# Shared transposes of both row tiles, and a new listing of every engine's steps

### What is the reference?

```python
x = x + conv_layer(layernorm(x))          # w_in, 4 taps, silu, gate, w_out
h1 = layernorm(layernorm(x)) * w + b
q = h1 @ wq + bq; k = h1 @ wk + bk; v = h1 @ wv + bv      # 16 heads of 128
q, k = rope(q), rope(k)
scores = q @ k.T / sqrt(128)              # masked: a row sees the keys up to its own position
probs = softmax(scores)                   # float32
h = x + (probs @ v) @ wo + bo
x = h + moe(layernorm(h))                 # 4 experts, the best 2 of each row
```

### Which lines change?

The own rows are stored in the order of blocks 4, 5, 6, 7, 3, 2, 1, 0, so the long tile comes first. Rows of block 4 don't see the keys of blocks 5 to 7, rows of block 5 not those of 6 and 7, and so on: their normalised probabilities there are zeros. GpSimd's norm_short is now 4 instructions instead of one (128, 96, 64 and 32 rows of 128 columns), and three of them write the short tile's probabilities of key blocks 1, 2 and 3 over those zeros, in the long tile's columns of key blocks 7, 6 and 5. T then turns 4, 1 and 4 blocks, 9 a head, and p_hi and p_lo split 512, 128 and 512 columns where it was 512, 512 and 384. U reads the key blocks from the new places. Its products of key blocks 0 to 4 keep their widths (512, 448, 384, 320, 256 columns); those of key blocks 5, 6 and 7 were 256 columns and are 192, 128 and 64. The mask grows from 1,024 to 1,536 columns. The hand-set times are replaced by a list of all steps in a new order (in the form step.index.pair), for the convolution too.

```diff
@@ -36,6 +36,11 @@
 HALVES = SEQ // HALF
 KB = SEQ // P
 OWN = P // CORES_PER_BATCH
+EARLY = KB // 2
+
+
+BLOCKS = (4, 5, 6, 7, 3, 2, 1, 0)
+LONG, SHORT = 0, 1
 ROWS = KB * OWN
 RT = ROWS // P
 SCALE = float(HD) ** -0.5
 
-CONV_AT = {
...
-PAIR_START = 959.21
-PAIR_PERIOD = 26.98
-PAIR_AT = {
-    "norm_short": [[24.31, 42.89], [40.34, 55.69], [43.02, 55.85]],
-    "T": [[-5.71, -0.8, 3.79, 13.03, 18.01, 20.85], [2.9, 3.96, 7.96, 14.81, 19.54, 25.61], [3.45, 7.97, 12.71, 18.17, 21.88, 26.17]],
-    "p_hi": [[0.11, 3.66, 10.86, 16.73, 20.7, 22.17], [2.77, 10.17, 14.92, 20.06, 23.92, 27.06], [9.1, 13.3, 21.38, 24.03, 25.1, 26.51]],
...
+LISTING = """
+stat.0.0 aggr.0.0 eps.0.0 power.0.0 norm.0.0 turn.0.0 x_hi.0.0 x_lo.0.0 in.0.0 wi_lo.0.0 stat.0.1 in.1.0
...
+r_lo.0.4 u_lo.0.2 T.0.3 swap.1.4 proj.2.4 p_hi.0.3 cos.1.4 sin.1.4 S.2.3 swap.2.4 p_lo.0.3 vo_lo.0.2 add.1.4
+S.3.3 max.2.3 T.1.3 sin.2.4 U.1.2 r_hi.1.4 max.3.3 exp.2.3 cos.2.4 vo_lo.1.2 exp.3.3 add.2.4 norm_short.0.3
+p_hi.1.3 r_lo.1.4 r_hi.2.4 recip.1.3 r_lo.2.4 norm_long.1.3 proj.3.4 u_hi.1.2 p_lo.1.3 T.2.3 u_lo.1.2 swap.3.4
...
+ORDER = [(op, int(k), int(u)) for op, k, u in (step.split(".") for step in LISTING.split())]
...
@@ -219,7 +217,7 @@
 
         self.weights = Weights(nc, sb, sem, t)
         self.ident = sb("ident", [P, P])
-        self.mask = sb("mask", [P, SEQ])
+        self.mask = sb("mask", [P, SEQ + HALF])
         self.rope = sb("rope", [P, 2, SEQ])
         self.rope_own = sb("rope_own", [P, 2, ROWS])
         self.bias = sb("bias", [P, 3, HEADS])
+
+
+def tile_of(g):
+
+    return (SHORT, LONG)[g]
 
 
 def conv_layer(nc, sh, t, ctx, room):
...
@@ -567,13 +570,14 @@
                 if g == 0:
                     pe.wait_ge(const_loaded, 16 * len(constants))
                 for r in range(TG):
-                    ins = nc.tensor.matmul(ps_t[r * OWN:(r + 1) * OWN, 0, 0:D], pick[:], xs[g][:, r, :], start=True, stop=True)
+                    at = OWN * BLOCKS[tile_of(g) * TG:].index(g * TG + r)
+                    ins = nc.tensor.matmul(ps_t[at:at + OWN, 0, 0:D], pick[:], xs[g][:, r, :], start=True, stop=True)
                 ins.then_inc(picked, 1)
             elif op == "own_turn":
@@ -649,8 +653,8 @@
 
     prob = [[sb(f"prob_{n}{j}", [P, w]) for n, w in (("long", SEQ), ("short", HALF))] for j in range(2)]
 
-    both = [[sb(f"both_{part}{i}", [P, KB // 2, 2, ROWS], F32R) for part in "hl"] for i in range(2)]
-    late = [[sb(f"late_{part}{i}", [P, KB // 2, 2, P], F32R) for part in "hl"] for i in range(2)]
+    slots = [[sb(f"slots_{part}{i}", [P, EARLY, 2, ROWS], F32R) for part in "hl"] for i in range(2)]
+    middle = [[sb(f"middle_{part}{i}", [P, 2, P], F32R) for part in "hl"] for i in range(2)]
     mixed = [sb(f"mixed_{part}", [P, DC, 2 * ROWS], F32R) for part in "hl"]
     value = [sb(f"value_{part}", [P, 2, ROWS], F32R) for part in "hl"]
     nmax, rsum, rinv = sb("nmax", [P, 4]), sb("rsum", [P, 4]), sb("rinv", [P, 4])
@@ -701,20 +705,32 @@
 
 
 
-    seen = 2 * OWN
-
     def turned_probs(part, p, j, c):
+
         if c == 0:
-            return late[p % 2][part][:, :, j, :]
+            return slots[p % 2][part][:, :, j, 0:P]
         if c == 1:
-            return both[p % 2][part][:, 0:2, j, :]
-        return both[p % 2][part][:, 2:4, j, seen:ROWS]
+            return middle[p % 2][part][:, j, :]
+        return slots[p % 2][part][:, :, j, P:ROWS]
 
     def turned_psum(c):
-        if c == 0:
-            return ps_t[:].rearrange("p (b q) -> p b q", q=P)
-        blocks = ps_t[:].rearrange("p (b q) -> p b q", q=ROWS)
-        return blocks if c == 1 else blocks[:, :, seen:ROWS]
+        if c == 1:
+            return ps_t[:, 0:P]
+        return ps_t[:].rearrange("p (b q) -> p b q", q=P)
+
+    def to_turn(j, c):
+
+        long, short = ([prob[j][which][:, b * P:(b + 1) * P] for b in range(n)] for which, n in ((LONG, KB), (SHORT, EARLY)))
+        return (long[0:EARLY], [long[EARLY]], [short[0]] + [long[KB - b] for b in range(1, EARLY)])[c]
+
+    def weighed(part, p, b):
+
+        if b < EARLY:
+            return slots[p % 2][part][:, b, :, 0:ROWS - b * OWN], slice(0, ROWS - b * OWN)
+        if b == EARLY:
+            return middle[p % 2][part][:], slice(0, P)
+        first = (b - EARLY) * OWN
+        return slots[p % 2][part][:, KB - b, :, P + first:ROWS], slice(first, P)
 
     def sync(sp):
@@ -735,11 +751,19 @@
                 pool.wait_ge(swapped, 6 * p + k + 1)
                 r, n = piece(k)[1], width(piece(k)[1])
                 nc.gpsimd.tensor_tensor(swp[:, k % 2, 0:n], swp[:, k % 2, 0:n], table(1, r), ALU.mult).then_inc(sin_done, 1)
-            elif op in ("norm_long", "norm_short"):
-                short, done = ((0, long_normed), (1, short_normed))[op == "norm_short"]
+            elif op == "norm_long":
                 pool.wait_ge(recip_done, 2 * p + k + 1)
-                nc.gpsimd.tensor_scalar(prob[k][short][:], prob[k][short][:], rinv[:, 2 * k + short:2 * k + short + 1], 1.0,
-                                        ALU.mult, ALU.mult).then_inc(done, 1)
+                nc.gpsimd.tensor_scalar(prob[k][LONG][:], prob[k][LONG][:], rinv[:, 2 * k:2 * k + 1], 1.0,
+                                        ALU.mult, ALU.mult).then_inc(long_normed, 1)
+            elif op == "norm_short":
+
+                pool.wait_ge(long_normed, 2 * p + k + 1)
+                for b in range(EARLY):
+                    n, cols = P - b * OWN, slice(b * P, (b + 1) * P)
+                    to = prob[k][LONG][0:n, (KB - b) * P:(KB - b + 1) * P] if b else prob[k][SHORT][:, cols]
+                    ins = nc.gpsimd.tensor_scalar(to, prob[k][SHORT][0:n, cols], rinv[0:n, 2 * k + 1:2 * k + 2], 1.0,
+                                                  ALU.mult, ALU.mult)
+                ins.then_inc(short_normed, 1)
             elif op == "qk_hi":
 
                 wait(pool, proj_done, 6 * (p - 1))
@@ -891,16 +915,13 @@
             elif op == "T":
                 j, c = k // 3, k % 3
                 pe.wait_ge(long_normed, 2 * p + j + 1)
-                if c:
+                if c == 2:
                     pe.wait_ge(short_normed, 2 * p + j + 1)
                 if p + k == 0:
                     pe.wait_ge(sh.gate_out, 2 * IB)
                 wait(pe, p_lo, 6 * p + k)
-                blocks = range(KB // 2, KB) if c == 0 else range(2 * c - 2, 2 * c)
-                parts = [(0, b) for b in blocks] if c == 0 else [(short, b) for b in blocks for short in (1, 0)]
-                for at, (short, b) in enumerate(parts):
-                    ins = nc.tensor.transpose(ps_t[:, at * P:(at + 1) * P], prob[j][short][:, b * P:(b + 1) * P],
-                                              sh.ident[:])
+                for at, block in enumerate(to_turn(j, c)):
+                    ins = nc.tensor.transpose(ps_t[:, at * P:(at + 1) * P], block, sh.ident[:])
                 ins.then_inc(t_done, 1)
             elif op == "U":
 
@@ -911,10 +932,9 @@
                 ring_free(pe, op, k, p)
                 out = ring(op, k, p).rearrange("p (j q) -> p j q", j=2)
                 for b in range(KB):
-                    first = b * OWN if b < KB // 2 else P
                     for n, (x, y) in enumerate(WHOLE):
-                        probs = both[p % 2][y][:, b, :, first:ROWS] if b < KB // 2 else late[p % 2][y][:, b - KB // 2]
-                        ins = nc.tensor.matmul(out[:, :, first:ROWS], sh.tok[x][:, b, k * P:(k + 1) * P], probs,
+                        probs, cols = weighed(y, p, b)
+                        ins = nc.tensor.matmul(out[:, :, cols], sh.tok[x][:, b, k * P:(k + 1) * P], probs,
                                                start=(b + n == 0), stop=(b == KB - 1 and n == 2))
                 ins.then_inc(u_done, 1)
             elif op == "V":
@@ -1297,9 +1317,10 @@
     cores = []
     for core in range(CORES):
         batch, part = divmod(core, CORES_PER_BATCH)
-        own = (np.arange(KB)[:, None] * P + part * OWN + np.arange(OWN)[None]).reshape(ROWS)
-
-        mask = np.where(np.arange(SEQ)[None] <= own[P:, None], 0.0, BIG).astype(np.float32)
+        own = (np.array(BLOCKS)[:, None] * P + part * OWN + np.arange(OWN)[None]).reshape(ROWS)
+
+        seen = np.where(np.arange(SEQ)[None] <= own[:, None], 0.0, BIG).astype(np.float32)
+        mask = np.concatenate([seen[:P], seen[P:, :HALF]], 1)
         cores.append({
             **same,
@@ -1320,4 +1341,5 @@
     build_program(nc, {name: v.shape for name, v in maps[0].items()})
     r = run(nc, maps, core_ids=list(range(CORES)))
     rows = np.stack([r.results[core]["out"] for core in range(CORES)])
-    return rows.reshape(BATCH, CORES_PER_BATCH, KB, OWN, D).transpose(0, 2, 1, 3, 4).reshape(BATCH, SEQ, D)
+    rows = rows.reshape(BATCH, CORES_PER_BATCH, KB, OWN, D)[:, :, np.argsort(BLOCKS)]
+    return rows.transpose(0, 2, 1, 3, 4).reshape(BATCH, SEQ, D)
```

(103 more changed lines are left out.)

27 lines of the change are left out of this document (3 added, 24 removed), and 4 rows, old and new, of the table CONV_AT.

### What did one profiled run look like?

One profiled execution on the slowest core, in us unless ns is written; L12 is line 12 of the kernel. 1 busy time (PEld: TensorE's weight loads), 2 busy tenths in 40 slices (PEclk: granted clock), 3 DMA queues, 4 the chain that ended last, 5 costly groups with the idle time before them and its releaser, 6 DMA issues.

```text
span 328.9 us, 4860 instructions; the slowest of 8 cores (323.3 to 328.9 us)
## 1 busy us (share of the span) xinstructions
PE 283.1 (86%) x1622; PEld 244.9 (74%) x1622; DVE 229.5 (70%) x468; ACT 196.5 (60%) x363; POOL 191.3 (58%) x199
## 2 busy tenths in 40 slices
...
DMA packets 7071, 15.78 MB, mean 48 GB/s; under 512 B 1796, under 2 KB 3848, under 8 KB 6920
## 3 DMA queue, kind: packets, MB, share of 16 engines
...
...
## 4 chain that ended last, share of the span: by engine, by line
PE 64%; DVE 13%; ACT 8%; issue 8%; POOL 3%; DMA 3%; SPq 0%; DVEq 0%; ACTq 0%; POOLq 0%
PE b_ps_ring L917 18%; PE b_ps_ring L869 13%; PE b_ps_long L889 7%; PE a_ps_in L597 6%; PE b_ps_t L902 5%; ACT b_swp L771 4%; PE b_ps_ring L928 3%; DMA a_wi<-w_in_t_dram 3%; PE b_ps_short L889 3%; PE c_ps_h L1172 2%; DVE b_ps_ring L816 2%; DVE a_ps_in L486 2%; PE a_ps_out L610 2%; PE b_ps_w L936 1%; DVE a_zn L461 1%
## 5 line engine op out<-in xcount | busy, mean ns | idle before, releaser
L771 ACT ACTIVATE b_swp<-b_ps_ring,bias 64x512 f32<-64x512 f32 (+1 forms) x96 | 58.7, 612 | 17.9 <-PE b_ps_ring L869 16.2
L737 POOL TENSOR_TENSOR b_swp<-b_swp,rope 128x512 f32<-128x512 f32 x32 | 41.4, 1296 | 41.1 <-ACT b_swp L771 40.5
L816 DVE SCALAR_TENSOR_TENSOR b_ps_ring<-b_ps_ring,bias,rope 128x512 f32<-128x512 f32 x32 | 24.1, 754 | 8.8 <-ACT b_swp L771 8.7
L823 DVE TENSOR_TENSOR b_ps_ring<-b_ps_ring,b_swp 128x512 f32<-128x512 f32 (+1 forms) x48 | 29.0, 604 | 1.3 <-POOL b_swp L737 0.6
L486 DVE SCALAR_TENSOR_TENSOR a_ps_in<-a_xi,a_par,a_ps_in 128x512 f32<-128x512 f32 x24 | 17.6, 750 | 13.4 <-ACT a_ps_in L397 12.6
L792 ACT ACTIVATE b_both_h<-b_ps_t 128x512 fp32r<-128x512 f32 (+1 forms) x32 | 17.4, 542 | 16.1 <-PE b_ps_t L902 16.0
L206 POOL TENSOR_TENSOR vo_l<-raw_vo,vo_h 128x512 fp32r<-128x512 f32 x20 | 25.8, 1291 | 0.9
L902 PE MATMUL b_ps_t<-ident,b_prob_long 128*128 128x128 f32 x128 | 25.7, 275 | 0.7 <-DVE b_both_l L841 0.6
L197 POOL TENSOR_TENSOR qk_l<-raw_qk,qk_h 128x512 fp32r<-128x512 f32 x20 | 25.8, 1293 | 0.6
L833 DVE CUSTOM_DVE_ANT_0 b_ps_long<-b_ps_long,mask 128x1024 f32<-128x1024 f32 x16 | 19.7, 1232 | 8.5 <-PE b_ps_long L889 8.5
L869 PE MATMUL b_ps_ring<-h_h,qk_h 128*128 128x512 f32 x64 | 23.1, 443 | 2.6 <-POOL qk_l L197 1.3
...
## 6 DMA issues: line engine op xcount, KB each, us to landing
...
```

What stands on the lines that cost most here:

```text
L737: nc.gpsimd.tensor_tensor(swp[:, k % 2, 0:n], swp[:, k % 2, 0:n], table(1, r), ALU.mult).then_inc(sin_done, 1)
L771: ins = nc.scalar.activation(swp[to, k % 2, 0:n], ring("proj", k, p)[of, 0:n], ACT.Identity, bias=sh.bias[of, int(r < 2), head:head + 1])
L816: nc.vector.scalar_tensor_tensor(out=ps, in0=ps, scalar=sh.bias[:, int(r < 2), head:head + 1], in1=table(0, r), op0=ALU.add, op1=ALU.mult) ...
L823: nc.vector.tensor_tensor(ps, ps, swp[:, k % 2, 0:n], ALU.add).then_inc(added, 1)
```

### What were the times without the change?

| | before |
|---|---|
| time, median of 3 runs | 330.81 us (330.1 to 331.54) |
| profiled execution: span of the slowest core (core 4) | 328.9 us |
| spans of the eight cores | 323.3 to 328.9 us |
| TensorE busy | 283.1 us, 86% |
| TensorE weight loads busy | 244.9 us, 74% |
| VectorE busy | 229.5 us, 70% |
| ScalarE busy | 196.5 us, 60% |
| GpSimd busy | 191.3 us, 58% |
| chain that ended last: share of TensorE | 64% |

### What was predicted before the run?

The prediction took TensorE as the limit where the change acts. Savings of 4.2 (transposes), 3 (U), 1.5 (last pair's chain) and 1 us (new listing) sum to 9.7 us, giving 321 us, range 312 to 330.

### Faster or slower?

Change in run time: -3.9%.

The kernel after the change takes 318.07 us (median of 4 runs, 317.09 to 319.07) against 330.81 us before: a ratio of 0.9612, with a 95% interval of 0.9591 to 0.9633, so 3.9% or 12.7 us faster. The prediction was 321 us, with a range of 312 to 330.

A forecast was written before the change was run, and what follows sets the result against it.

The forecast's parts named there:

- 48 transposes fewer: In T on TensorE: three transposes a head go, at 0.09 us each, which saves 4.2 us.
- the narrower products of U: In U on TensorE: products of 256 columns become 192, 128 and 64; 3 us saved was taken.
- a floor of 0.1 us: In U: a product takes near 0.1 us whatever its width, so U saves about 2 us, not 8.4.
- a busy TensorE turns saved work into saved time nearly one for one: In the head pairs: TensorE is busy 26.84 of 27 us, so work removed there should shorten the pair almost equally.
- the new order is worth about 1 us: In the convolution and first pair, where TensorE idles: the new listing may gain or lose; 1 us of gain taken.
- The end: In the last pair's serial chain of T, p_hi and p_lo: shorter T and smaller split save about 1.5 us.
- GpSimd's four instructions for one: In norm_short on GpSimd: four instructions take twice the 693 ns of one, 11 us in all, absorbed by slack.
- The way to the other side: In U: narrow float32r products take twice a 256-column group's time, costing 17 us, ending at 341; slower by over 0.5%: 0.08.

### Why was the prediction right, and which step of it was wrong?

The kernel went from 330.8 to 318.1 us. The main cause is the two parts of the change together: the shared turns (9 transposes a head where it was 12) take the short tile out of the second turning step T, and the new order is built on that. Alone, with the old order, the shared turns took 328.1 us, a gain of 3.7; alone, with the old turns, the new order took 339.5 us. On top of the shared turns, the new order as far as the first scores brought 322.7 us, and the rest of it 318.1. In ratios to the time before, that is 0.9888, then 0.973, then 0.9612: 3.7, 5.2 and 3.9 us, and by place 7.5 us ahead of the first pair's U and 3.9 in the last two pairs (median core). With just the old wait for the short tile put back into the finished kernel it took 338.9 and 339.6 us, so the new order can't do without the shared turns as it stands. That is what the wait would cost in this order, not what its removal gained: in the kernel before, TensorE waits for the short tile once, for 0.7 us (core 0), and with the old turns and norm_short moved early the new order took 328.7 us (one execution). The prediction, 321 us, was right in its direction and its range, but its sum was made of two errors that partly cancel. That it came within 3 us is in part luck.

- **That 48 transposes fewer (4.2 us) and the narrower products of U (3 us) take some 7 us of TensorE's time away: the size was nearly right.** A transpose costs 0.09 us in a row, 48 are gone. A U fell from 3.69 to 3.56 us, 16 of them give 2.1 us; the prediction found 2 by a floor of 0.1 us and then took 3. Together 6.3 us. The nine narrow products stand 0.10 us apart, at 192 as at 64 columns. The Trainium skill, "TensorE: Matmul & The Clock Gate", section "LDWEIGHTS (loading the stationary operand)", gives a weight load as its columns over 1.2, an estimate of 107 ns for 128 columns, and under "Back-to-back issue gap" says that both the load and the product set the distance in such a stream. The trace comes near that: 102 ns, the same for 64 as for 192 columns. The second section also gives 81 ns for a product of 128 columns in such a stream; here it took 102.
- **That a busy TensorE turns saved work into saved time nearly one for one: too much.** With the turns alone a pair in the middle fell by 0.51 us (24.45 to 23.94), where 6 transposes and 2 U are worth 0.54 + 0.26 = 0.8 us. The whole kernel gained 3.7 us by that part (ratio 0.9888), where the prediction counted 8.7. In the finished kernel five pairs in the middle take 121.8 us against 121.7 before: nothing of it is left there.
- **That the new order is worth about 1 us: this is the step that failed.** On top of the shared turns it took the kernel from 0.9888 to 0.9612 of the time before, some 9 us. On the median core of one execution each it starts the U of pair 0 at 122.0 us instead of 131.9 (129.5 before the change) and shortens the end (pair 5 to 7) from 37.0 to 33.9 us; it costs 2.7 us in the middle. It works where TensorE waits and not where it is busy. The prediction looked for the gain where TensorE is busiest; it had seen that TensorE idles in the front, and took 1 us for it without working that out.
- **The clock in the front was left out of the sum.** From 80 to 100 us the granted clock is 0.82 before and 0.98 after (mean of the cores), 0.76 with the turns alone in the old order and 0.92 with the new order up to the first scores. The new order starts the projections at 60.6 us, inside the convolution, instead of 80.1, and the first scores at 89.0 instead of 94.5. Up to the U of pair 0 TensorE idles for 28.0 us where it idled for 33.0, and is busy for 94.4 where it was 97.4 (median core). So some 5 of the 7.5 us are idle time. For the busy part, 15.2 us of work in that window x 0.16 is an estimate of 2.4 us by the clock, and fewer products run ahead of the cut (448 instead of 462). Whether starting the projections early would do all this alone wasn't tried.
- **The end, 1.5 us by the shorter step of T and its smaller split: half of it.** The turns alone give 0.8 us from pair 5 to 7; the other 3.1 come with the order. It sets W products of an earlier pair between the last turning steps; that these are what gives the 3.1 us is argued, not shown. In the chain of waits after, beside the split that T waits for:
```profile
270.20 0.61 ACT b_slots_h L816
270.84 0.70 DVE b_slots_l L865
271.97 0.71 PE b_ps_w L956 x6
272.75 0.63 PE b_ps_t L924 x4
```

- **GpSimd's four instructions for one, twice the time and no loss: the time was right.** From the first of them to the start of the next step they take 1.39 us, where one took 0.69. No run changed them alone; with them and the shared turns in the old order the pair in the middle still got shorter. What cost time on GpSimd was where norm_short stands in its queue: moved early, with the old turns, it took the kernel from 339.5 to 328.7 us.
- **The way to the other side, narrow float32r products at twice the time and 341 us:** did not happen, they stand 0.10 us apart where those of 256 columns stand 0.12 apart. The kernel can get to 339 us, but by a wait.
- **Not in the prediction: the slowest core.** It counts, and the cores were 5.6 us apart before and 2.5 after (3.4 to 7.6 in eight executions of the kernel before, 2.1 to 3.9 in four of the one after). Their median gained 10.8 us, the metric 12.7.

Open: why the new order costs 2.7 us in the middle. On core 0 the last of the five pairs takes 25.36 us and the others 23.81 to 24.49, where each took 23.94 in the steady part of the old order. TensorE's idle stretches there are short (2.4 us in all on core 0, none over 0.6), and no run took one of them away.
